# Cross attention with top-64 selection: the sinking offset moved from GpSimd to one more pass on ScalarE

### Which function is being tuned?

```python
scores = jnp.einsum('bhqa,bhka->bhqk', q, k) * SCALE
soft = jax.nn.softmax(scores, axis=-1)
vals, idx = jax.lax.top_k(soft, 64)
hard = jnp.zeros_like(soft).at[b_i, h_i, q_i, idx].set(vals)
w = hard / (hard.sum(axis=-1, keepdims=True) + 1e-09)
e = jnp.einsum('bhqv,bhva->bhqa', w, v)
```

### Which lines change?

After each sign pass ScalarE waits for its completion and runs a second pass over the same tile, in place: relu(-2^100 * sign + 2^99), which is 0 or about 1.5 * 2^100. GpSimd's scaling pass is gone; it subtracts the offset from the scores in one operation. The bias of the second pass is a constant column, set once.

```diff
@@ b_signs (ScalarE)
                 nc.scalar.activation(b_sgn[:, k, :], b_x[:, 2 * j + k, :], ACT.Sign, scale=-1.0,
                                      bias=b_edge[:, j % 2, k, 0:1],
-                                     accum_out=b_cnt[:, j % 2, k:k + 1]).then_inc(sem("b_signs"), 1)
+                                     accum_out=b_cnt[:, j % 2, k:k + 1]).then_inc(sem("b_counted"), 1)
+                act.wait_ge(sem("b_counted"), i * 8 + (2 * j + k + 1))
+                nc.scalar.activation(b_sgn[:, k, :], b_sgn[:, k, :], ACT.Relu, scale=-SUNK,
+                                     bias=b_lift).then_inc(sem("b_signs"), 1)
@@ b_below (GpSimd)
                 n = 2 * j + k
+                wait(pool, "b_cut", i * 4 + (j - 1))
                 pool.wait_ge(sem("b_signs"), i * 8 + (n + 1))
-                pool.sem_inc(sem("b_sinking"), 1)
-                nc.gpsimd.tensor_scalar(b_sgn[:, k, :], b_sgn[:, k, :], -1.0, SUNK / 2, ALU.add,
-                                        ALU.mult).then_inc(sem("b_sunk"), 1)
-                wait(pool, "b_cut", i * 4 + (j - 1))
-                pool.wait_ge(sem("b_sunk"), i * 8 + (n + 1))
-                nc.gpsimd.tensor_tensor(b_z[:, n % 4, :], b_x[:, n, :], b_sgn[:, k, :], ALU.add).then_inc(sem("b_z"), 1)
+                nc.gpsimd.tensor_tensor(b_z[:, n % 4, :], b_x[:, n, :], b_sgn[:, k, :], ALU.subtract).then_inc(sem("b_z"), 1)
@@ setup (VectorE)
+            nc.vector.memset(b_lift, SUNK / 2)
```

More of the change, by code:

```diff
@@ L201, in decoder @@
         b_half = b.take(2)
+        b_lift = b.take(1)
         b_pos = b.take(2)
```

### What did one profiled run look like?

One profiled execution on the slowest core, in us unless ns is written; L12 is line 12 of the kernel. 1 busy time (PEld: TensorE's weight loads), 2 busy tenths in 40 slices (PEclk: granted clock), 3 DMA queues, 4 the chain that ended last, 5 costly groups with the idle time before them and its releaser, 6 DMA issues.

```text
span 1607.6 us, 24580 instructions
## 1 busy us (share of the span) xinstructions
PE 1239.7 (77%) x5424; PEld 949.8 (59%) x5424; DVE 1306.7 (81%) x6061; ACT 945.4 (59%) x1732; POOL 703.5 (44%) x405
## 2 busy tenths in 40 slices
PE   5796288778878777777878778777835789999987
PEld 2552177767767666666766767666813455555564
DVE  5445999999999999999999999999468744554545
ACT  4334676766866767667666666766411377774331
POOL 0400676767767667666666766767301000000000
PEclk9888555555555555555555555555558789999978
DMA  8014000000000000000000000000000211110001
GB/s 301 0 62 147 24 15 16 10 10 19 10 10 20 10 10 19 10 10 14 15 10 11 18 10 10 16 4 1 1 2 1 91 42 44 45 43 5 1 1 53
DMA packets 34606, 45.83 MB, mean 29 GB/s; under 512 B 5330, under 2 KB 27396, under 8 KB 33796
## 3 DMA queue, kind: packets, MB, share of 16 engines
q1 hardware_dynamic: 34564, 45.34, 8.7%
HBM read 36.41 MB, written 8.91 MB: 28 GB/s over the span
## 4 chain that ended last, share of the span: by engine, by line
DVE 62%; PE 23%; issue 7%; ACT 3%; DMA 2%; SPq 1%; POOL 1%; DVEq 0%; POOLq 0%; ACTq 0%
DVE work L1376 16%; DVE work L1421 9%; DVE work L1397 8%; DVE work L1407 6%; DVE work L1403 6%; PE wide L480 5%; PE bank L745 5%; DVE work L1388 4%; PE wide L473 3%; DVE work L1393 2%; PE wide L735 2%; PE bank L754 2%; PE bank L463 1%; DVE work L1410 1%; PE wide L726 1%
## 5 line engine op out<-in xcount | busy, mean ns | idle before, releaser
L586 PEld LDWEIGHTS bank<-vB,yT 128*128 128x128 f32 x2048 | 452.6, 333 | 0.0
L586 PE MATMUL bank<-vB,yT 128*128 (+1 forms) x2048 | 439.7, 366 | 0.0
L977 ACT ACTIVATE work<-work 128x1024 bf16<-128x1024 f32 x128 | 145.9, 1140 | 304.9 <-DVE work L1410 304.9
L1184 POOL TENSOR_SCALAR work<-work 128x1024 bf16<-128x1024 bf16 x128 | 133.9, 1046 | 346.9 <-ACT work L977 341.5
L1188 POOL TENSOR_TENSOR work<-work 128x1024 f32<-128x1024 f32 x128 | 272.6, 2130 | 20.6 <-POOL work L1184 10.1
L1376 DVE MAX8 work<-work 128x8 f32<-128x64 f32 x2048 | 265.1, 208 | 0.0
L1421 DVE MAX8 work<-work 128x8 f32<-128x1024 f32 x128 | 154.2, 1214 | 0.0
L986 ACT ACTIVATE work<-work 128x1024 bf16<-128x1024 f32 x128 | 149.5, 1168 | 4.2 <-DVE work L1427 4.2
L988 ACT ACTIVATE work<-work 128x1024 f32<-128x1024 f32 x128 | 148.8, 1163 | 0.0
L998 ACT ACTIVATE yT<-wide 128x512 f32<-128x512 f32 x256 | 139.9, 606 | 6.9 <-PE wide L574 6.9
L562 PE MATMUL wide<-work 128*128 128x512 bf16 x256 | 119.0, 617 | 21.7 <-DMA work<-bk_dram 12.6
(11 more groups left out here) (262 smaller groups left out, 2245.8 us busy)
## 6 DMA issues: line engine op xcount, KB each, us to landing
work<-bk_dram SPq DMA_DIRECT2D x64, 96.0 KB
bk_dram<-work SPq DMA_DIRECT2D x8, 384.0 KB, 4.9
work<-bq_dram SPq DMA_DIRECT2D x64, 48.0 KB
work<-dq_dram SPq DMA_DIRECT2D x64, 48.0 KB
work<-dk_dram SPq DMA_DIRECT2D x64, 48.0 KB
vB<-in_ctxV SPq DMA_DIRECT2D x1, 2176.0 KB, 8.9
ctxT<-in_ctxT SPq DMA_DIRECT2D x1, 2048.0 KB, 16.9
work<-bk_dram SPq DMA_DIRECT2D x32, 64.0 KB
```

The costliest lines, as they stand in the source:

```text
L586: last = nc.tensor.matmul(bank[j % 2][:, k * V1:(k + 1) * V1], b_pT[:, k, kt * P:(kt + 1) * P], vB[:, bass.ds((i * 2 + j // 2) * (CTB * V1 ...
L977: nc.scalar.activation(b_sgn[:, k, :], b_x[:, 2 * j + k, :], ACT.Sign, scale=-1.0, bias=b_edge[:, j % 2, k, 0:1], accum_out=b_cnt[:, j % 2 ...
```

### How fast was the old version?

| what | value |
|---|---|
| time, median of 3 runs (lowest to highest) | 1608.67 us (1608.49 to 1609.0) |
| the profiled execution: its own time, its span | 1609.43 us, 1607.6 us |
| busy in the span: PE, DVE, ACT, POOL | 77%, 81%, 59%, 44% |
| busy in the 1000 us from 180 to 1180 us: PE, DVE, ACT, POOL | 767.38, 966.03, 678.02, 668.87 us |
| first sign pass (L977) of five pairs in a row starts at | 725.65, 739.75, 756.51, 773.29, 787.57 us |
| chain that ended last | DVE 62%, PE 23%, issue 7%, ACT 3% |

### What happened to the run time?

New time over old: 2.921, so slower.

The changed kernel took 4696.94 us (median of 4 executions, 4695.21 to 4700.19), the kernel before 1608.58 us beside it: a ratio of 2.921, 95% interval 2.916 to 2.926. Ratios and their intervals are taken over fast executions alone, because on one chip two of seven executions of the kernel before were over 1.5% above its fastest.

What follows compares the result with a forecast made beforehand. VectorE, busy 966 of 1000 us, was taken to bound the stage; L1427 held more, L1388 freed and L1397 held as before made slots about 16.0 us against 15.5, times 64, +32 us: 1640 us, range 1590 to 1662.

Steps and rivals of the forecast that it cites:

- the mechanism: In the loop's slots, VectorE's time hangs on where GpSimd's operations fall; the change only shifts GpSimd; four slots took 61.9 us.
- GpSimd's subtraction starts about 2.6 us behind the signal: First sinking pass on GpSimd, counted from the edge signal: starts after two ScalarE passes, about 2.6 us; before, 2.65 to 2.8.
- the second L1427: VectorE's L1427 coming at 2.63 us: expected held in nearly all slots, 2.0 us more in two of four.
- L1388 comes free: VectorE's L1388: second sinking pass ends near 7.2 instead of 8.3 us, saving 0.8 us per slot not already free.
- L1397 is held as before: VectorE's L1397: GpSimd's products move back by 2.4 us, to 10.2 us, and meet it; about 2 us held, as before.
- The forecast's +32 us: Whole loop: every slot about 16.0 us against 15.5, times 64, gives +32 us.
- the 16.0 said: Time of every slot of the loop after the change: about 16.0 us against 15.5.
- The forecast's other branch: Sinking pass 0.1 us later, L1427 slips through, slots 12.8 and 17.3 us: 1578 us; faster overall had chance 0.32.

### Why was the prediction wrong, and where it was right?

**The main cause.** The forecast was 1640 us (1590 to 1662); the changed kernel measured 4696.94 us against 1608.58. Of the 3088 us more, 3061.5 us are a branch that the kernel before leaves untaken and that was taken here: the exact fallback behind the loop, eight passes of MAX8 and of MATCH_REPLACE8 for each of 128 tiles. It ran from the flag at 1193.73 us to the next step at 4259.74 us, where the kernel before needed 4.5 us. With the record of right rows preset to 0, so that every row counts as wrong, the kernel before ran the same block in 3065.1 us and took 4672.24 us as a whole, so that this time is the fallback's own, with or without the change.

**The step that failed.** The prediction summed the loop alone and put the branch behind it at nothing, without a reason. It neither named the branch as a risk nor gave it a chance or a price; taken, it cost 3061.5 us. The block stands in the program, and 16 * 1.21 us * 128 = 2.5 ms can be worked out beforehand from the 1.21 us that one MAX8 over 1024 columns takes in the trace of before (L1421; an estimate that gives MATCH_REPLACE8 the same time and leaves out all else of the block).

**What raised the flag is not shown.** Four executions of the changed kernel, those of the first measurement, took the fallback. Four later executions of the same text did not, nor did ten more that differed from it only by marks inside the fallback; these fourteen were spread over three chips. Which chip the first four ran on is not recorded. In one execution with the fallback left out over half of the last tile's offsets were 0, some were 1.5 * 2^100 and some 2^99, none lay below 0 or above 1.5 * 2^100, and no row was flagged; whether other values stood in between was not counted, and that execution is no witness for the first four. Moved columns alone, in the kernel before, changed nothing in one execution (1608.13 us). Identity in place of Relu, or offsets of 2^40 instead of 2^100, also ran without the fallback (1638.33 and 1636.36 us), but since the unaltered kernel does too, neither speaks for or against a fault in the Relu pass. Still standing are a Relu or subtraction that goes wrong only on some chip or in some state, a hole in the program (a word read before anything wrote it, or an order of two engines that no wait enforces), and an accident outside the program. No run here tells them apart; the kernel before never took the branch in any run beside these.

**The loop: the mechanism held, and the sizes partly made up for each other.** VectorE was said to bound the loop, and to lose its time to GpSimd's operations. Three of its instructions carry it: L1427 (9 columns, picks the exact cut, twice a pair), L1388 (10 columns, the first guess of a cut) and L1397 (128 columns, takes the candidates above the guess away). Said: GpSimd's subtraction starts about 2.6 us behind the signal, ahead of the second L1427, which is then held in nearly all slots instead of every second. In the changed kernel it starts at 716.83 us, 2.50 us behind the sign pass, and the second L1427 takes 2.08 us; one L1427 is held in 62 of 64 slots, in 30 before, and the total rose from 81.5 to 138.8 us. Said: L1388 comes free, 0.8 us less in each slot where it was still held. It fell from 895 to 190 ns, 45.1 us in all, more than the sum allowed: it had been held in nearly every slot before. Said: L1397 is held as before. That step missed: it was held longer, +15.2 us. The forecast's +32 us were 2.0 us in half of the 64 slots for L1427 (+64), nothing for L1397 and what is left, about -32, for L1388; measured were +57.3, +15.2 and -45.1, in all +27.7 us at the end of the loop, 15.9 us a slot against the 16.0 said. So the sum came closer than its terms, which is luck in part. Without the fallback the changed kernel took 1636.8 us where 1640 were forecast, a ratio of 1.018 (1.016 to 1.020) to the kernel before: a loss of under 2% that repeats.

**That it is VectorE held by GpSimd, not ScalarE's added work.** With one wait moved, so that GpSimd subtracts only when L1427 is done, and all passes of the change kept, the kernel took 1537.65 us, a ratio of 0.970 (0.965 to 0.975) to the kernel before on that chip, which ran there anywhere from 1581.67 to 1608.52 us. The loop in its trace was 98.6 us shorter than in the changed kernel. No L1427 was held any more, 22.8 us in total instead of 138.8. L1397 fell too, to 511 ns on average instead of 1179, and two other lines rose (L1424 from 12.6 to 45.9 us, L1471 from 11.4 to 39.2), so that what L1427 alone is worth was not measured. ScalarE's 147 us of new passes fit into the idle time ahead of its sign pass, which shrank from 304.9 to 188.5 us in the changed kernel and to 67.2 us with the wait moved. The forecast's other branch, L1427 slipping through by itself, was priced at 1578 us; no run here has that alone.

**What holds VectorE.** In the changed kernel a small VectorE instruction that starts 0.10 us behind GpSimd's subtraction ends with it: 716.93 + 2.08 = 719.01 us against 716.83 + 2.16 = 718.99 us. Held in these traces were L1427 (up to 2.2 us instead of 0.2), L1397 (up to 2.3 us instead of 0.3) and L1471 (612 ns on average with the wait moved), each with two inputs in SBUF, the on-chip memory, and the plain tensor_scalar lines L1388 (895 ns before) and L1424 (718 ns with the wait moved). Others were not: whether GpSimd was busy or idle, MAX8 over 64 columns (L1376) took 0.20 to 0.22 us each before and after the change, MATCH_REPLACE8 (L1407) 0.26 to 0.28 us, and L1452, which has one of its two inputs in PSUM, TensorE's output memory, up to 0.16 us. In the kernel before:

```profile
728.28 2.13 POOL L1188 TENSOR_TENSOR work<-work 128x1024 f32<-128x1024 f32 x1
...
728.36 0.16 DVE L1452 SCALAR_TENSOR_TENSOR work<-work,bank 128x2 f32<-128x2 f32 x1
...
733.77 2.13 POOL L1195 TENSOR_TENSOR w_qkvT<-work 128x1024 f32<-128x1024 f32 x1
...
734.16 0.34 DVE L1393 TENSOR_SCALAR_CACHE_REDUCE work<-work 128x128 f32<-128x128 f32 x1
```

The Trainium skill, page "SBUF — State Buffer", section "Who interferes with whom", states that VectorE and GpSimd share one port pair under an exclusive lock, that a VectorE instruction takes part in it when it is in a 2-port mode, or has two SBUF inputs while the GpSimd instruction reads SBUF, and that issue order decides who blocks. The trace agrees on which lines are held, but no view shows the mode of L1388 and L1424, and on the order it agrees where the starts lie 0.1 us apart; nearer than that it shows both outcomes (below). The same page's rule lets tensor_scalar with an accumulator output go free; L1393 shows it, 0.34 us at 734.16 while GpSimd's L1195 ran from 733.77.

### What carries over to other kernels?

Before pricing a change to a value that feeds a data-dependent branch, look for the branch, price its untaken side and give it a chance of its own, however equal the arithmetic looks. When a first measurement is far off, execute the unaltered kernel again beside the first experiments; without it, variants that run well prove nothing. Where VectorE bounds a loop and GpSimd's operations hold it, as here, work moved off GpSimd is worth what it does to the starts of those operations: 0.13 us earlier behind the sign pass (2.50 us against 2.63) cost 57 us at one line and gave 45 back at another, and one moved wait took the ratio from 1.018 to 0.970.

### What did the runs show of the hardware that was not expected?

The same text took a branch on computed data in four executions and not in four others, with the same loop to 0.5 us in each of three VectorE groups; ten more executions, with marks inside the fallback, did not take it either. And the order of two instructions that start 0.1 us apart decides 2 us in each slot: a second L1427 that started 0.10 us or more ahead of GpSimd's subtraction always ran free in the kernel before (728.17 us against 728.28), and one 0.09 to 0.10 us behind it was held in all 40 cases of the changed kernel (716.93 against 716.83). With a lead of 0.03 to 0.04 us the start alone does not tell. In the kernel before 30 of 31 such L1427 were held (742.35 against 742.38), in the changed kernel only 5 of 45 (716.80 against 716.83 ran free, in 0.20 us), and why is not shown.
